# Setup beside the first image, alternating score banks, GpSimd's negated row maxima, and the row maximum first in VectorE's tick

### Which function is being tuned?

```python
t = cbs(ln_c(x), cv1_w, cv1_bn, 0)                 # 1x1 convolution, batch norm, silu
ys = [t[:, :64], t[:, 64:]]
for i in range(2):
    yi = ys[-1]
    z = cbs(yi, m_cv1_w[i], m_cv1_bn[i], 1)        # 3x3 convolution
    q, k, v = split(conv2d(z, m_qkv_w[i]))         # 4 heads of 16 channels
    a = softmax(einsum('bhdi,bhdj->bhij', q, k + rw + rh) / 4)
    z = einsum('bhij,bhdj->bhdi', a, v)
    ys.append(yi + silu(bn(conv2d(z, m_cv2_w[i]))))
x = x + cbs(concatenate(ys), cv2_w, cv2_bn, 0)
t = tokens(x); n = ln_t(t)
q = n @ W_q; sim = q . keys                        # 2 x 8 heads x 64 keys
scores, idx = top 16 of (top 16 of sim[0] + top 16 of sim[1])
h = gelu(n . down[idx]) * softmax(scores)
out = t + h . up[idx]
```

### Which lines change?

- The setup's loads, transposes and constants are split in a first part (cv1 and layer 0) and a rest. Batch-norm columns are issued from ScalarE's queue, the first image is loaded first and in two halves, and the rest of the transposes and the fold stand in the ticks -27 to -15 of the schedule. The raw weights lie in TC instead of F and R1. The table of positions is summed on GpSimd.
- The difference matmul has bank 3. The other score matmul alternates between banks 2 and 4; the even shifted matmul takes the one of these that it leaves, the odd one has bank 5.
- The negation and splitting of the row maxima, and the difference of the two halves of F, are moved from VectorE to GpSimd.
- In VectorE's tick the row maximum and the normalising steps stand in front of the chain's and the output's evacuations.

```diff
-GEN, FFN, MX, ST, CH, PV = 0, 1, (2, 3), (4, 5), 6, 7
+GEN, FFN, DIF, TURN, SECOND, CH, PV = 0, 1, 3, (2, 4), 5, 6, 7
...
+        FIRST_TURNED = [(cv1_t[:, 0:64], nat_cv1[64:128, :], 128, 64, 0), (cv1_t[:, 64:128], nat_cv1[0:64, :], 128, 64, 0),
+                        (cv1_bias[:, 0:64], bias_parts[64:128, 0, :], 3, 64, 0),
+                        (cv1_bias[:, 64:128], bias_parts[0:64, 0, :], 3, 64, 0)] + transposed_layer(0)
...
+        FIRST_LOADS = [(nat_cv1[:, :], cv1_w.rearrange("o i a b -> o (i a b)"))] + loads_of_layer(0)
...
+        TURN_FIRST, SET_CONSTANTS, SET_POS, PREPARE_REST, TURN_REST, FOLD = -50, -50, (-33, -32), -27, -16, -15
...
         @block.sync
         def _(sp):
-            for to, of in LOADS:
-                sp.dma_start(to, of).then_inc(loaded, 16)
+            for half in range(2):
+                sp.dma_start(half_of(X, half), half_of(x[0], half)).then_inc((x0_in, x1_in)[half], 16)
+            for to, of in FIRST_LOADS:
+                sp.dma_start(to, of).then_inc(first_loaded, 16)
+            for to, of in REST_LOADS:
+                sp.dma_start(to, of).then_inc(rest_loaded, 16)
...
         @block.gpsimd
...
+            def negated_parts(a, half):
+                q = 2 * a + half
+                pool.wait_ge(mx_done, 16 * q + 16)
+                if q > 1:
+                    pool.wait_ge(nt_ready, q - 1)
+                of = mx[:, half, :, :].rearrange("p i h -> p (i h)")
+                pool.tensor_tensor(nparts[:, half, :, 0], minus[:, :], of, ALU.mult).then_inc(nmax_ready, 1)
+                pool.tensor_tensor(nmax[:, :], minus[:, :], of, ALU.mult).then_inc(nmax_ready, 1)
+                pool.wait_ge(nmax_ready, 2 * q + 2)
+                pool.tensor_tensor(nparts[:, half, :, 1], nmax[:, :], nparts[:, half, :, 0],
+                                   ALU.subtract).then_inc(nb_ready, 1)
+
+            def difference(k):
+                pool.wait_ge(f_ready, 2 * k + 2)
+                if k > 0:
+                    pool.wait_ge(d3_ready, k)
+                pool.tensor_tensor(Fd[:, :], half_of(F, 1), half_of(F, 0), ALU.subtract).then_inc(fd_ready, 1)
...
         @block.scalar
         def _(act):
+            for to, of in BN_LOADS:
+                act.dma_start(to, of).then_inc(bn_loaded, 16)
...
-                    act.activation(P[:, done % 2, h, :], PS[:, ST[n % 2], :], ACT.Exp,
+                    act.activation(P[:, done % 2, h, :], PS[:, SECOND if h % 2 else TURN[1 - part], :], ACT.Exp,
...
         @block.vector
...
             for g in range(FIRST_TICK, END_TICK):
+                if g == TURN_FIRST:
+                    prepare_first()
+                    take_turned(FIRST_TURNED, 0)
+                if g == PREPARE_REST:
+                    prepare_rest()
+                if g == TURN_REST:
+                    take_turned(REST_TURNED, len(FIRST_TURNED))
+                if g == FOLD:
+                    take_fold()
+                for i, o in images(g):
+                    for l in range(LAYERS):
+                        a, rel = RANK[l, i], o - START[l]
+                        if 0 <= rel < 32:
+                            row_max(a, rel)
+                        if rel - 1 in PROJECT:
+                            normalise(a, *PROJECT[rel - 1])
                 for i, o in images(g):
                     if o - 1 in CLOSE:
                         close(i, *CLOSE[o - 1])
...
-                for i, o in images(g):
-                    for l in range(LAYERS):
-                        a, rel = RANK[l, i], o - START[l]
-                        if rel in (16, 32):
-                            negated_parts(a, rel // 32)
-                        if 0 <= rel < 32:
-                            row_max(a, rel)
-                        if rel - 1 in PROJECT:
-                            normalise(a, *PROJECT[rel - 1])
...
-                pe.matmul(PS[:, MX[1], :], Qs[l][0:SPLIT_ROWS, h, q0:q0 + 128], Kd[l][:, h, :],
+                pe.matmul(PS[:, DIF, :], Qs[l][0:SPLIT_ROWS, h, q0:q0 + 128], Kd[l][:, h, :],
                           start=True, stop=True).then_inc(md_ready, 1)
-                if pair >= 1:
-                    pe.wait_ge(mx_done, pair)
-                pe.matmul(PS[:, MX[0], :], Qs[l][0:SPLIT_ROWS, h, q0:q0 + 128], Ks[l][0:SPLIT_ROWS, h, 0:HALF],
+                if pair >= 2:
+                    pe.wait_ge(mx_done, pair - 1)
+                if shifted_before(g):
+                    pe.wait_ge(p_ready, 2 * shifted_before(g) - 1)
+                pe.matmul(PS[:, TURN[n % 2], :], Qs[l][0:SPLIT_ROWS, h, q0:q0 + 128], Ks[l][0:SPLIT_ROWS, h, 0:HALF],
                           start=True, stop=True).then_inc(ma_ready, 1)
...
                 if n >= 2:
-                    pe.wait_ge(p_ready, n - 1)
-                pe.matmul(PS[:, ST[n % 2], :], Ks[l][:, h, 128 * c:128 * c + 128], half_of(Qs[l][:, h, :], half),
+                    pe.wait_ge(p_ready, n - 1 if n % 2 or n < 4 else n - 3)
+                if n % 2 == 0 and pairs_before(g):
+                    pe.wait_ge(mx_done, pairs_before(g))
+                pe.matmul(PS[:, SECOND if n % 2 else TURN[1 - n // 2 % 2], :], Ks[l][:, h, 128 * c:128 * c + 128], half_of(Qs[l][:, h, :], half),
                           start=True, stop=True).then_inc(st_ready, 1)
```

More of the change, by code:

```diff
@@ L136, in build @@
         TC = [sb(f"TC{i}", [128, PX]) for i in range(2)]
+        nat_cv1, nat_cv2 = TC[0][:, 0:128], TC[0][:, 128:384]
+        nat_qk = TC[0][:, 384:640].rearrange("p (l a c) -> p l a c", l=LAYERS, a=2)
+        nat_v = TC[0][0:HC, 640:896].rearrange("p (l a c) -> p l a c", l=LAYERS, a=2)
+        raw_m2 = TC[0][0:HC, 896:1024].rearrange("p (l c) -> p l c", l=LAYERS)
+        nat_m2 = TC[1][0:HC, 0:256].rearrange("p (l h c) -> p l h c", l=LAYERS, h=HEADS)
+        nat_down = TC[1][0:NC, 256:384]
+        raw_rw = TC[1][:, 384:448].rearrange("p (l w) -> p l w", l=LAYERS)
+        raw_rh = TC[1][:, 448:512].rearrange("p (l w) -> p l w", l=LAYERS)
+        nat_cv2b = TC[1][:, 512:512 + HC + 1]
         rstd2 = [sb(f"rstd2{i}", [128, TILES]) for i in range(2)]
@@ L162, in sem @@
             return ctx.enter_context(nc.semaphore(name))
-        loaded = ctx.enter_context(nc.semaphore("loaded"))
+        bn_loaded = ctx.enter_context(nc.semaphore("bn_loaded"))
+        first_loaded = ctx.enter_context(nc.semaphore("first_loaded"))
+        rest_loaded = ctx.enter_context(nc.semaphore("rest_loaded"))
+        pos_ready = ctx.enter_context(nc.semaphore("pos_ready"))
         const_ready = ctx.enter_context(nc.semaphore("const_ready"))
@@ L206, in half_of @@
             return ap[:, half * HALF:(half + 1) * HALF]
[L209 to L213, removed]
@@ L246, in build, with transposed_layer @@
-        for p in range(2):
-            LOADS.append((nat_keys[:, p, :, :], keys[:, :, p, :].rearrange("h k d -> k h d")))
+        def transposed_layer(l):
+            out = [(conv_pairs[:, l, dy, :], nat_conv[:, l, 3 * dy:3 * dy + 2, :].rearrange("p t n -> p (t n)"),
+                    128, HC, 0) for dy in range(3)]
+            out += [(conv_rest[:, l, dy, :], nat_conv[:, l, 3 * dy + 2, :], HC, HC, 0) for dy in range(3)]
+            out.append((conv_bias[:, l, :], bias_parts[0:HC, 2 + l, :], 3, HC, 0))
+            out += [(qk_t[:, l, :], nat_qk[:, l, :, :].rearrange("p a c -> p (a c)"), 128, 128, 0),
+                    (v_t[:, l, :], nat_v[:, l, :, :].rearrange("p a c -> p (a c)"), 128, HC, 0)]
+            return out
@@ new lines, in build @@
+        REST_TURNED += transposed_layer(1)
+        REST_TURNED += [(m2_t[:, l, :], nat_m2[:, l, :, :].rearrange("p h c -> p (h c)"), 128, HC, 0) for l in range(LAYERS)]
+        for m in range(8):
+            REST_TURNED.append((wq_t[:, m, :], nat_wq[:, 128 * m:128 * m + 128], 128, 128, 0))
+            REST_TURNED.append((keys_t[:, m, :], nat_keys[:, m // 4, 2 * (m % 4):2 * (m % 4) + 2, :]
+                                .rearrange("p h c -> p (h c)"), 128, KEYS, 0))
+        REST_TURNED.append((down_t[:, :], nat_down[:, :], 128, NC, 0))
@@ new lines, in build, with turned_bank @@
+        TURN_BANKS = [n for n in range(8) if n != CH]
+        NTR = len(FIRST_TURNED) + len(REST_TURNED)
+        def turned_bank(n, rows, cols, at0):
+            return PS[at0:at0 + rows, TURN_BANKS[n % 7], 0:cols]
+        BN_LOADS = [(bn_cols[:, 0, :], cv1_bn.rearrange("s c -> c s")), (bn_cols[:, 1, :], cv2_bn.rearrange("s c -> c s"))]
+        for l in range(LAYERS):
+            BN_LOADS += [(bn_cols[0:64, 2 + l, :], m_cv1_bn[l].rearrange("s c -> c s")),
+                         (bn_cols[0:64, 4 + l, :], m_cv2_bn[l].rearrange("s c -> c s"))]
@@ new lines, in loads_of_layer @@
+        def loads_of_layer(l):
+            out = [(raw_conv[:, l, :], m_cv1_w[l].rearrange("o i a b -> o (i a b)"))]
+            for a in range(2):
+                out += [(nat_qk[:, l, a, :], m_qkv_w[l, 0:128].rearrange("o i a b -> o (i a b)")),
```

(158 more changed lines are left out.)

68 lines of the change are left out of this document (20 added, 48 removed).

### What did one profiled run look like?

How to read it: one execution, slowest core, us unless ns; L and a number is a source line. 1 busy time by engine, 2 the same in 40 slices (tenths; PEclk the granted TensorE clock), 3 DMA queues, 4 the chain that set the end, 5 groups by cost and what they waited for, 6 DMA issues and landing times. The chain is left out here.

```text
span 1848.1 us, 28841 instructions
## 1 busy us (share of the span) xinstructions
PE 1503.2 (81%) x6366; PEld 493.4 (27%) x6366; DVE 1338.5 (72%) x8828; ACT 1139.9 (62%) x2203; POOL 596.2 (32%) x1074
## 2 busy tenths in 40 slices
PE   1748889999989998999898999899988897678432
PEld 0312222223222323233223322332223222222110
DVE  3224143435898879888978888888888888888886
ACT  0026637876686768766867777777777865366221
POOL 3010120221244324433424343434333325323443
PEclk9957969999999999989999999999999999679655
DMA  1040223413041304130221204030403002100000
GB/s 46 18 75 18 49 56 61 79 48 47 16 79 54 44 25 80 51 47 25 53 54 44 46 32 81 29 61 27 74 28 44 10 27 56 21 24 7 6 1 12
DMA packets 49317, 76.34 MB, mean 41 GB/s; under 512 B 12436, under 2 KB 22264, under 8 KB 49144
## 3 DMA queue, kind: packets, MB, share of 16 engines
q1 hardware_dynamic: 49144, 74.51, 19.8%
HBM read 45.64 MB, written 24.12 MB: 38 GB/s over the span
## 5 line engine op out<-in xcount | busy, mean ns | idle before, releaser
L672 ACT ACTIVATE P<-PS 128x512 f32<-128x512 f32 x1024 | 557.2, 602 | 70.9 <-PE PS L1164 66.6
L941 DVE CUSTOM_DVE_ANT_0 above<-PS,above 128x512 f32<-128x512 f32 x512 | 350.5, 685 | 281.9 <-ACT above L680 265.2
L680 ACT ACTIVATE above<-PS 128x512 f32<-128x512 f32 x512 | 308.1, 602 | 307.6 <-PE PS L1139 305.4
L1164 PE MATMUL PS<-Qs,Ks 98*128 98x512 bf16 x1024 | 325.0, 396 | 15.8 <-ACT P L672 10.5
L1143 PE MATMUL PS<-Ks,Qs 96*128 96x512 bf16 x512 | 214.5, 419 | 111.2 <-DVE mx L941 110.0
L1175 PE MATMUL PS<-P,vt 128*32 128x512 f32 x2048 | 292.7, 646 | 2.9 <-ACT P L672 2.9
L1139 PE MATMUL PS<-Kd,Qs 96*128 96x512 bf16 x512 | 214.9, 420 | 31.1 <-ACT above L680 15.0
L1109 PE MATMUL PS<-sim_w,TC 128*128 128x512 f32 x256 | 159.9, 709 | 66.3 <-ACT sim L633 65.4
L868 DVE MATCH_REPLACE8 simr<-srt,sim 128x64 f32<-128x64 f32 x1024 | 200.4, 208 | 0.2 <-issue 0.2
L470 POOL TENSOR_TENSOR shf<-srt 128x256 f32<-128x256 f32 x64 | 39.2, 613 | 429.4 <-DVE srt L874 429.4
L1164 PEld LDWEIGHTS PS<-Qs,Ks 98*128 98x128 bf16 x1024 | 100.3, 101 | 156.8 <-ACT P L672 48.6
(11 more groups left out here) (173 smaller groups left out, 2039.2 us busy)
## 6 DMA issues: line engine op xcount, KB each, us to landing
part_scratch<-parts SPq DMA_DIRECT2D x48, 256.0 KB, 2.0
Qs<-part_scratch SPq DMA_DIRECT2D x96, 128.0 KB, 5.0
Ks<-part_scratch SPq DMA_DIRECT2D x96, 128.0 KB, 5.9
Kd<-difference_scratch SPq DMA_DIRECT2D x96, 64.0 KB, 7.7
Y<-Y SPq DMA_DIRECT2D x32, 136.0 KB, 2.3
X<-in_x SPq DMA_DIRECT2D x8, 512.0 KB, 7.6
t_scratch<-F SPq DMA_DIRECT2D x8, 512.0 KB, 3.2
T_res<-t_scratch SPq DMA_DIRECT2D x8, 512.0 KB, 3.7
```

Source lines behind the costliest of these rows:

```text
L672: act.activation(P[:, done % 2, h, :], PS[:, ST[n % 2], :], ACT.Exp, scale=float(HD) ** -0.5).then_inc(p_ready, 1)
L680: act.activation(above[pair % 2][:, :], PS[:, MX[1], :], ACT.Relu).then_inc(above_ready, 1)
L941: dve.tensor_tensor_reduce(out=above[pair % 2][:, :], in0=PS[:, MX[0], :], in1=above[pair % 2][:, :], scale=1.0, scalar=LEAST, op0=ALU.add ...
L1164: pe.matmul(PS[:, ST[n % 2], :], Ks[l][:, h, 128 * c:128 * c + 128], half_of(Qs[l][:, h, :], half), start=True, stop=True).then_inc(st_rea ...
```

### What were the times without the change?

| | us |
|---|---|
| median of 3 runs | 1858.01 |
| the runs | 1849.67, 1859.92, 1858.01 |
| the profiled execution | 1849.89 |
| its span | 1848.1 |
| TensorE busy in the span | 1503.2 (81%) |
| VectorE busy | 1338.5 (72%) |
| ScalarE busy | 1139.9 (62%) |
| GpSimd busy | 596.2 (32%) |

### What was expected?

The serial start and the steady stretch, where TensorE's and VectorE's queues take turns, were taken to decide: 1858 - 40 (start) - 33 (steady stretch) = 1785 us, range 1748 to 1822.

### What happened to the run time?

The edit cost 1.1% of the run time.

The changed kernel takes 1875.72 us (median of 4 runs, 1871.18 to 1877.57) against 1853.84 us before (4 runs, 1843.62 to 1859.92). The ratio is 1.0109, with a 95% interval of 1.0072 to 1.0146: it is slower by about 1.1%. The profiled execution took 1876.72 us, its span is 1874.9 us.

What follows compares the result with a forecast made beforehand.

Steps and rivals of the forecast that it cites:

- The start: Serial setup before the first scores: first cv1 matmul near 30 us instead of 73.0, 43 us saved, 40 us net.
- The maximum in front of the evacuations: Steady stretch, VectorE's tick: an earlier maximum, with GpSimd's share, recovers under half of TensorE's 77.7 us wait, 33 in 1,100.
- Less a little for evacuations that come later.: Steady stretch: later evacuations take a little off the 35 to 40 us gained over 1,400 us, leaving 33 us.
- way to slower: Evacuations behind a maximum and its wait: if every second of 152 holds TensorE up, 80 us back, 1898 us; slower 0.05.
- The banks and GpSimd's share: Steady stretch: subtractions (24 us of VectorE) and negations to GpSimd bring the maximum forward, within the 33 us; banks move the wait.
- the alternating banks: Steady stretch: they move TensorE's wait for the maximum behind one more matmul, to the even shifted matmul, without abolishing it.
- the sixteen subtractions moved to GpSimd: Steady stretch: 16 subtractions of 1.53 us each, 24 us of VectorE, given to GpSimd to bring the maximum forward.

### Why was the prediction wrong?

The main cause: VectorE's row maximum, put in front of the evacuations, costs 72 us. With the order alone put back the changed kernel took 1803.5 us for 1875.7; with the order alone put into the kernel before, that took 1928.0 us for 1855.0. Without it the change would have been a gain of 2.6%. The runs add up: the new start alone took 1797.5 us, with the banks and GpSimd's share 1803.5 us, and with the order as well 1875.7 us.

- **The start.** The forecast was that the first image, waiting only for its own loads, would reach its first convolution (cv1) near 30 us and that 40 us net would be saved. The mechanism was right and the size a little low: cv1 stands at 26.3 us, the first score matmul at 78.2 for 124.0, and with the new start as the only change the kernel took 1797.5 us for 1855.0, 57 us less (41 to 62 by the interval). The transposes and the fold that were put off did fit in front of the first score matmul, where TensorE waits for the DMA that brings the stacked keys; that wait shrank from 14.7 to 9.5 us.
- **The maximum in front of the evacuations.** This step failed: "Taking the maximum before the evacuations ... brings the maximum forward. I count under half of the wait recovered", 33 us gained. TensorE's wait for the maximum did shrink, from 77.7 to 18.7 us in 1,100, by more than was forecast; but with the evacuations in front it is 29.3 us already, so the order accounts for only 10.6 us of that. And the maximum cannot come before ScalarE's positive part, which needs TensorE's difference matmul of the same tick and stands behind ScalarE's steps of the tick before. VectorE idled in front of the maximum for 234.7 us instead of 141.9, now with the evacuations behind it. The Trainium skill ("PSUM — Partial Sum Buffer", Engine vs sequencer instructions) says that VectorE's queue is strictly first in, first out. This trace agrees: in a tick near 1100 us, the evacuation of a qk matmul (queries and keys) stood behind 1.79 us of idle time and began 4.34 us after its matmul, where the kernel before took 1.26 us. Chain steps whose halves stand in neighbouring ticks share one bank, so TensorE waits for the first half's evacuation. Over the kernel's sixteen pairs of qk matmuls, the starts of first and second half lie 66.3 us apart in sum instead of 46.8 us: 19.5 us more in this step alone. In which steps the rest of the loss arises was not traced.
- **"Less a little for evacuations that come later."** This is the term of the sum that was mis-sized: taken as a little, it measured 72 us. The prediction's way to slower had it: each evacuation behind a maximum and its wait, 80 us back and 1898 us in all, with a chance of one in twenty for slower. The row that priced it, 141.9 us of idle time in front of the maximum, was in view; that idle time was harmless as long as the evacuations stood in front of it. That 80 comes so near to 72 is in part luck: it supposed that every second of 152 evacuations holds TensorE up by 1.06 us, while TensorE's single waits for the evacuation between two qk matmuls are up to 1.98 us and a quarter of the loss went with the normalising steps. It also priced work and wait together, 0.68 + 0.38 us, and the work alone added nothing to the time. With difference matmul and positive part made a tick earlier, the kernel takes 1798.6 us with the maximum in front and 1799.7 us with the evacuations in front; that another wait, TensorE's for exponentials (85 and 91 us), hides a cost of the work there is not ruled out.
- **The banks and GpSimd's share.** The forecast counted them into its 33 us. With the banks, GpSimd's share and the new start, but the old order, the kernel took 1803.5 us; with the new start alone, 1797.5 us: their intervals overlap almost wholly, so no gain can be told. The forecast said that the alternating banks only move a wait. In 1,100 us TensorE's wait for the maximum fell from 71.6 to 29.3 us between these two kernels, but its larger waits come to 77 us for 84 in sum, as those for exponentials, for the positive part and for GpSimd's copy of the reciprocals grew. VectorE's 29 us less work in the steady stretch (813.3 to 784.4) did not shorten the whole. Two sizes of the forecast were off besides: 33 us in 1,100 make 42 us over 1,400 and not 35 to 40, and the sixteen subtractions moved to GpSimd take 21.1 us of VectorE in the trace before, not 24.
- **The clock.** More than half of what the two stretches grew by, 57 of 73 us, stands in the trace not as idle time but as busy time of the same matmuls. In the first four passes over the scores TensorE was busy 340.8 us for 307.9 us, at a mean granted clock of 0.80 of full speed for 0.89; 307.9 us times 0.89/0.80 are 342.5, so there the clock is enough for it. In the steady stretch it is not: the clock fell from 0.96 to 0.95, worth some 9 us by the same estimate, and TensorE's busy time grew by 25 us. The clock has two levels, 2.4 and 1.2 GHz, and stood at the lower one for 503 us of the changed kernel, 390 us of the kernel before, 499 us with only the order changed, 384 us with only the start changed and 432 us with the order put back, there in that kernel's slowest execution. The order brings the low clock with it, and the start does not. What it costs can be estimated from executions of one program: the kernel before spanned 1840.2 us at a mean clock of 0.897 and 1856.8 us at 0.886, which is 44 us more at the lower level and 17 us more in all. If the clock is the whole of that difference, the 72 us more of low clock (503 for 432) are 27 us, less than half of what the order costs. The Trainium skill ("TensorE: Matmul & The Clock Gate", What's actually happening) says that the clock follows how busy TensorE has been of late. That fits these runs, 499 us at the lower level for 390 with the order alone changed; that the clock is a consequence of the waits and not a second cause was not isolated by a run of its own. Nor was it settled why banks and GpSimd's share lower it in the first passes (0.90 to 0.82).

### What carries over to other kernels?

Before an instruction is moved forward in an in-order queue, look at the idle time that the profile shows in front of it: in these runs it moved with it and then stood in front of what had been ahead. What is ready goes first; what waits for a path through two other engines goes behind it, or its input is made a tick earlier. And where two parts of a change can be separated, price them separately: a start worth 57 us hid in a kernel that was 22 us slower.

### What did the runs show of the hardware that was not expected?

- In the new start a copy of 128x64 elements on VectorE took 4.22 us beside GpSimd's two sums of the position tables; such a copy took 0.20 us in the kernel before. The kernel before, then the changed kernel:

```profile
31.90 0.20 DVE L827 COPY R<-F 128x64 f32<-128x64 f32 x1
...
34.57 4.22 DVE L911 COPY TC<-TC 128x64 f32<-128x64 f32 x1
...
34.97 3.76 POOL L502 TENSOR_TENSOR pos<-TC 128x1024 f32<-128x1024 f32 x2
```

  The Trainium skill ("SBUF — State Buffer", Who interferes with whom) states that copies on VectorE can enter a mode in which they and GpSimd lock each other out for a whole instruction. The trace fits in that the copy ends with the sums, 0.06 us after them. It had started 0.40 us before the first of them, and lasted through both. It held nothing up here: VectorE's next step for the first image, at 48.06 us, came after 6.88 us of idle time.
- The subtraction of two halves of F took 1.53 us on VectorE in the mean of the ten between 400 and 1500 us, and 1.26 us on GpSimd. But VectorE's first one, at 101.2 us, took 0.69 us, and one that ran beside a GpSimd subtraction took 1.83 us: VectorE is the faster of the two when nothing disturbs it. The negation's three operations take about 0.22 us each on GpSimd.
